# Sixteen expert tiles' outputs kept in memory and added to the tokens behind the last gather

**Profile.** The page is one execution under the profiler, slowest core; times in us unless marked ns, Lnnn a source line. Parts: engine busy times, 40 slices in busy tenths (PEclk is TensorE's granted clock), DMA queues, the critical chain, the costliest instruction groups (busy, mean ns, idle before and its releaser), DMA issues.

```text
span 2607.9 us, 36162 instructions
## 1 busy us (share of the span) xinstructions
PE 2065.3 (79%) x9654; PEld 1611.9 (62%) x9654; DVE 1222.8 (47%) x4360; ACT 681.6 (26%) x1545; POOL 1813.2 (70%) x1818
## 2 busy tenths in 40 slices
PE   1777778778888887977878887887877887987896
PEld 0334445566666666766566776766755766765785
DVE  6345446446446445536445545544635544634210
ACT  4001011213312322313213322322312312323342
POOL 1777777777777777777777777777777777773121
PEclk9677778889988988989888888988988888988898
DMA  8944343555555555554555555555555556454563
GB/s 298 325 121 118 111 150 110 169 173 167 166 176 151 171 168 170 151 176 139 175 170 160 160 170 168 152 168 171 168 172 145 157 164 190 128 164 134 159 197 84
DMA packets 205721, 428.08 MB, mean 164 GB/s; under 512 B 37264, under 2 KB 123408, under 8 KB 205520
## 3 DMA queue, kind: packets, MB, share of 16 engines
q0 software_dynamic: 96912, 237.85, 33.0%
q1 hardware_dynamic: 107456, 186.79, 21.8%
q10 hardware_dynamic: 1152, 1.06, 0.1%
HBM read 378.52 MB, written 47.03 MB: 163 GB/s over the span
## 4 chain that ended last, share of the span: by engine, by line
POOL 34%; PE 31%; DMA 14%; issue 14%; DVE 3%; ACT 1%; ACTq 1%; DVEq 0%; SPq 0%; POOLq 0%
POOL gathered L501 28%; DMA gathered<-normed_nodes,src_sb 14%; PE window L567 11%; PE down_bank L659 8%; PE up L648 7%; POOL expert_queues L513 3%; POOL out L523 3%; PE node L591 2%; PE node L609 1%; DVE select L788 1%; DMA w_all<-x 0%; ACT w_all L386 0%; PE node L584 0%; PE xt_bank L636 0%; DVE agg L820 0%
## 5 line engine op out<-in xcount | busy, mean ns | idle before, releaser
L501 POOL DMA_INDIRECT gathered<-normed_nodes,src_sb x1612 | 1551.2, 962 | 544.3 <-issue 504.4
L567 PE MATMUL window<-gathered,select 128*128 128x256 f32 x3224 | 1081.3, 452 | 446.3 <-DMA gathered<-normed_nodes,src_sb 365.7
L567 PEld LDWEIGHTS window<-gathered,select 128*128 128x128 f32 x3224 | 637.1, 220 | 751.7 <-issue 488.5
L788 DVE TENSOR_SCALAR select<-const,rel_sb,wgt_sb 128x128 f32<-128x128 f32 x1612 | 542.8, 364 | 950.0 <-PE window L567 920.0
L648 PEld LDWEIGHTS up<-xt,w_now 128*128 128x128 f32 x3296 | 428.3, 205 | 45.7 <-ACT xt L442 26.7
L648 PE MATMUL up<-xt,w_now 128*128 128x128 f32 x3296 | 431.1, 289 | 16.6 <-ACT xt L442 16.2
L659 PE MATMUL down_bank<-w_all,hid_t 128*128 x1648 | 413.9, 397 | 6.4 <-issue 3.7
L659 PEld LDWEIGHTS down_bank<-w_all,hid_t 128*128 128x128 f32 x1648 | 323.5, 200 | 64.7 <-issue 18.8
L453 ACT ACTIVATE hid_t<-up,small 128x128 f32<-128x128 f32 x824 | 235.6, 369 | 359.8 <-PE up L648 347.5
L523 POOL DMA_INDIRECT out<-y_sb,x_in x103 | 165.6, 1607 | 184.0 <-DVE y_sb L996 159.6
L442 ACT ACTIVATE xt<-xt_bank,small 128x128 f32<-128x128 f32 x206 | 83.7, 454 | 779.7 <-issue 652.6
(11 more groups left out here) (140 smaller groups left out, 1109.7 us busy)
## 6 DMA issues: line engine op xcount, KB each, us to landing
w_now<-expert_w SPq DMA_DIRECT2D x103, 1024.0 KB, 6.3
gathered<-normed_nodes,src_sb POOLq DMA_INDIRECT x1612, 2.8
x_in<-expert_queues SPq DMA_DIRECT2D x103, 129.0 KB, 3.9
bias<-expert_b SPq DMA_DIRECT2D x103, 128.0 KB, 6.2
w_all<-expert_w SPq DMA_DIRECT2D x8, 1024.0 KB, 16.5
w_all<-x SPq DMA_DIRECT2D x7, 896.0 KB, 11.8
normed_nodes<-w_all SPq DMA_DIRECT2D x7, 896.0 KB, 5.6
own_terms<-w_all SPq DMA_DIRECT2D x7, 896.0 KB, 12.3
```

Of the source, the lines that this page charges most:

```text
L501: pool.indirect_dma_start(gathered[:, n % RING, :], None, x_scratch, bass.IndirectOffsetOnAxis(ap=src_sb[:, n:n + 1], axis=0)).then_inc(s_ ...
L567: nc.tensor.matmul(window[i % 2][:, 0:D], select[:, n % SELS, :], gathered[:, n % RING, :], start=(n % WINDOW == 0), stop=(n + 1 == edge_s ...
L788: dve.tensor_scalar(select[:, n % SELS, :], iota, rel_sb[:, n:n + 1], wgt_sb[:, n:n + 1], ALU.is_equal, ALU.mult).then_inc(s_select, 1)
```

**Timings so far.**

| | before |
|---|---|
| median of three runs | 2608.62 us |
| the profiled execution | 2609.67 us |
| its span in the profile | 2607.9 us |
| TensorE matmuls busy | 2065.3 us (79%) |
| VectorE busy | 1222.8 us (47%) |
| ScalarE busy | 681.6 us (26%) |
| GpSimd busy | 1813.2 us (70%) |
| gathers on GpSimd | 1612, 962 ns each |
| adds of expert outputs on GpSimd | 103, 1607 ns each |

**Reference program.**

```python
msgs = v[src] * edge_weight[:, None]              # v: layernorm(x)
agg = segment_sum(msgs, dst)
h = relu(layer_norm((agg + epsilon * v) @ w1.T + b1, g1, beta1))
x = x + relu(layer_norm(h @ w2.T + b2, g2, beta2))
xt = layernorm(x)
probs = softmax(xt @ Wr + br)
top_p, top_idx = top_k(probs, 2)
weights = top_p / top_p.sum(-1, keepdims=True)
xe = layernorm(xt) * ln_g[e] + ln_b[e]            # for each expert e
y = gelu(xe @ W1[e] + b1[e]) @ W2[e] + b2[e]
x = x + sum over the two experts of weights * y
```

**Patch.** Sixteen expert tiles, spread evenly over those among the edge tiles, are held: their weighted output is stored from `y_sb` to a tensor in memory, `kept`, and their 128 token numbers are copied to `held_to`. Behind the last edge tile the stored outputs are loaded into the 16 buffers of `gathered`, and GpSimd adds them to the tokens from there: nine from the end of the edge tiles on, at a distance of 3.5 beats, and seven at every second expert tile behind that. The waits on the count of adds are split into adds made at once (`s_added`) and late ones (`s_late`); an add still waits for all adds issued before it.

```diff
+HELD = 16
+HELD_EARLY = 9
...
+        early = [j for j in range(self.SLOTS) if self.moe_beat[j] + 24 < self.ET]
+        self.held = [early[(2 * n + 1) * len(early) // (2 * HELD)] for n in range(HELD)]
+        late = [j for j in range(self.SURE) if self.pair_of[j] == self.NQ - 2 and self.tail[j] or self.pair_of[j] == self.NQ - 1]
+        self.held_beat = [self.ET + 1 + 3.5 * n for n in range(HELD_EARLY)]
+        self.held_beat += [self.moe_beat[late[2 * n + 1]] + 18 for n in range(HELD - HELD_EARLY)]
+
+    def held_before(self, j):
+        return sum(h < j for h in self.held)
+
+    def added_before(self, j):
+        return j - self.held_before(j)
...
                 if j >= X_RING:
-                    sp.wait_ge(s_added, 16 * (j - X_RING + 1))
+                    sp.wait_ge(s_yw, j - X_RING + 1)
+                    sp.wait_ge(s_added, 16 * plan.added_before(j - X_RING + 1))
...
+                if j in plan.held:
+                    yield plan.moe_beat[j] + 20
+                    k = plan.held.index(j)
+                    sp.wait_ge(s_yw, j + 1)
+                    sp.dma_start(kept[k * P:(k + 1) * P, :], y_sb[:, j % 2, :]).then_inc(s_kept, 16)
+
+            def bring_back(k):
+                yield max(ET, plan.held_beat[k] - 8) if k < RING else plan.held_beat[k] - 4
+                if k == 0:
+                    sp.wait_ge(s_partial, ET)
+                    sp.wait_ge(s_kept, 16 * HELD)
+                if k >= RING:
+                    sp.wait_ge(s_late, 16 * (k - RING + 1))
+                sp.dma_start(gathered[:, k % RING, :], kept[k * P:(k + 1) * P, :]).then_inc(s_back[k % RING], 16)
...
+            def others_done(j):
+                if j == 0:
+                    pool.wait_ge(s_pad, 16)
+                else:
+                    pool.wait_ge(s_added, 16 * plan.added_before(j))
+                if late:
+                    pool.wait_ge(s_late, 16 * late)
...
             def add_outputs(j):
                 pool.wait_ge(s_yw, j + 1)
                 pool.wait_ge(s_x1_stored, 16 * (plan.pair_of[j] + 1))
-                if j == 0:
-                    pool.wait_ge(s_pad, 16)
-                else:
-                    pool.wait_ge(s_added, 16 * j)
+                others_done(j)
...
             def tile_out(j):
+                nonlocal newest
                 yield plan.moe_beat[j] + (15 if plan.tail[j] else 23)
-                add_outputs(j)
+                if j not in plan.held:
+                    add_outputs(j)
+                newest = j + 1
+
+            def late_out(k):
+                nonlocal late
+                yield plan.held_beat[k]
+                pool.wait_ge(s_back[k % RING], 16 * (k // RING + 1))
+                others_done(newest)
+                pool.indirect_dma_start(out, bass.IndirectOffsetOnAxis(ap=held_to[:, k:k + 1], axis=0), gathered[:, k % RING, :], None,
+                                        compute_op=ALU.add).then_inc(s_late, 16)
+                late = k + 1
...
                 if j >= 2:
-                    dve.wait_ge(s_added, 16 * (j - 1))
+                    dve.wait_ge(s_added, 16 * plan.added_before(j - 1))
+                    if plan.held_before(j - 1):
+                        dve.wait_ge(s_kept, 16 * plan.held_before(j - 1))
                 y = y_sb[:, j % 2, :]
+                if j in plan.held:
+                    k = plan.held_before(j)
+                    dve.tensor_copy(held_to[:, k:k + 1], x_in[:, j % X_RING, D:D + 1].bitcast(I32))
```

More of the change, by code:

```diff
@@ L119, in gnn_moe @@
     base = nc.dram_tensor("own_terms", (NODES, D), F32, kind="Internal").ap()
+    kept = nc.dram_tensor("kept_outputs", (HELD * P, D), F32, kind="Internal").ap()
     queue = nc.dram_tensor("expert_queues", (E * CAP + P, ROW), F32, kind="Internal").ap()
@@ L205, in gnn_moe @@
         pad = sb("pad", [P, ROW])
+        held_to = sb("held_to", [P, HELD], I32)
         x_in = sb("x_in", [P, X_RING, ROW])
@@ L246, in gnn_moe @@
             "slot_rows_turned", "slot_rows_scaled", "up_ready", "gelu_ready", "down_ready", "down_biased", "slot_output_weighted", "slot_output_added"))
+        s_kept, s_back, s_late = sem("output_kept"), [sem(f"kept_output_loaded{r}") for r in range(RING)], sem("kept_output_added")
         block = ctx.enter_context(nc.Block())
@@ L362, in tile_loads @@
                 load_bias(j)
-            weave([pair(q) for q in range(NQ)] + [tile_loads(j) for j in range(plan.SURE)], lambda n: None, ET)
+                if j in plan.held:
[11 more added lines that the diff above has]
+                sp.dma_start(gathered[:, k % RING, :], kept[k * P:(k + 1) * P, :]).then_inc(s_back[k % RING], 16)
+            weave([pair(q) for q in range(NQ)] + [tile_loads(j) for j in range(plan.SURE)] + [bring_back(k) for k in range(HELD)], lambda n: None, ET)
             for j in range(plan.SURE, SLOTS):
@@ L514, in pair @@
                                                 rows[:, r, c, i, :], None).then_inc(s_sent[r], 16)
+            late = 0
+            def others_done(j):
[5 more added lines that the diff above has]
+                    pool.wait_ge(s_late, 16 * late)
             def add_outputs(j):
@@ L518, in add_outputs @@
                 pool.wait_ge(s_x1_stored, 16 * (plan.pair_of[j] + 1))
-                if j == 0:
-                    pool.wait_ge(s_pad, 16)
-                else:
-                    pool.wait_ge(s_added, 16 * j)
+                others_done(j)
                 pool.indirect_dma_start(out, bass.IndirectOffsetOnAxis(ap=x_in[:, j % X_RING, D:D + 1].bitcast(I32), axis=0), y_sb[:, j % 2, :], None,
                                         compute_op=ALU.add).then_inc(s_added, 16)
+            newest = 0
             def tile_out(j):
+                nonlocal newest
                 yield plan.moe_beat[j] + (15 if plan.tail[j] else 23)
-                add_outputs(j)
-            weave([pair(q) for q in range(NQ)] + [tile_out(j) for j in range(plan.SURE)], step, ET)
+                if j not in plan.held:
[9 more added lines that the diff above has]
+                late = k + 1
+            weave([pair(q) for q in range(NQ)] + [tile_out(j) for j in range(plan.SURE)] + [late_out(k) for k in range(HELD)], step, ET)
             pool.wait_ge(s_list, NQ)
@@ L536, in _ @@
                     add_outputs(j)
-                    pool.wait_ge(s_added, 16 * (j + 1))
+                    pool.wait_ge(s_added, 16 * plan.added_before(j + 1))
                 pool.wait_ge(s_list, NQ)
-            pool.wait_ge(s_added, 16 * plan.SURE)
+            pool.wait_ge(s_added, 16 * plan.added_before(plan.SURE))
+            pool.wait_ge(s_late, 16 * HELD)
         @block.tensor
```

**After the run.** Run time stayed within half a per cent, down by 0.31%.

The changed kernel took 2599.01 us, the median of eight runs (2594.79 to 2602.14); the kernel before took 2607.32 us on the same chip (eight runs, 2604.41 to 2608.72). The ratio is 0.9969, 95% interval 0.9958 to 0.9979: about 8 us (0.3%) faster, where 30 us were forecast. The profiled execution took 2595.89 us, with a span of 2593.8 us. These two lie 13.8 us apart (2609.67 and 2595.89 us) where the medians lie 8.3 us apart, so the traces overstate the gain by some 5 us.

A forecast was written before the change was run, and what follows sets the result against it. The prediction took GpSimd to bound the kernel where the change acts, with TensorE following the gathers. From 2608.6 us it took 31.7 us for sixteen adds and added 2 us for the added work: 2579 us, between 2572 and 2592 us.

The forecast's parts named there:

- GpSimd bounds the gather stretch, and each add taken out of it is worth 1.98 us: Gather stretch: GpSimd fills 498.5 of 500 us; sixteen adds leaving it save 16 x 1.98 = 31.7 us.
- TensorE kept up: Gather stretch: TensorE would be busy some 84% instead of 83%, so it should not become the limit.
- One add lands within 4.58 us, so three fit into two expert tiles of 7.5 us: Tail: an add lands within 4.58 us, so three adds of 4.6 us fit into two tiles of 7.5 us.
- the term of 2 us for all the added work: Added stores, loads, VectorE copies and late adds: little of it on the path, 2 us taken off the gain.
- The nine adds ahead of the tail would end in time for the last pair's scatter: Behind the gathers: nine late adds end near 2388 us, before the last pair's rows are ready near 2394 us.
- The way to slower, three adds that take longer than two expert tiles: Tail: adds landing in about 8 us make three take 24 us against 15, giving about 2640 us; slower had chance 0.07.

**Why the prediction was right in the gathers and wrong in the tail.**

The prediction was 2579 us, between 2572 and 2592; 2599.01 us were measured. Faster was forecast and came, but by 8.3 us where 30 were forecast.

- **GpSimd bounds the gather stretch, and each add taken out of it is worth 1.98 us: right, a little too small.** 31.7 us were forecast; the last gather came 34.0 us earlier, 2.1 us for each add, and what gave the other 2.3 us stays open. TensorE kept up: GpSimd's work and its 0.30 us pauses still fill 498.5 of 500 us.
- **One add lands within 4.58 us, so three fit into two expert tiles of 7.5 us: this step failed, and with it the term of 2 us for all the added work.** The 4.58 us were read from two adds at the very end of the kernel before (2577.07 and 2581.65 us), whose last 1 MB weight load was issued at 2563.59 us, 13.5 us ahead. In the tail of the changed kernel 21 steps of the chain took 6.5 us each, so three take 19.4 us against 15.0. VectorE then waits for an output buffer, TensorE waits for VectorE, and 23.2 of the 36.7 us by which the tail began earlier were given back: 15.6 us of waits, and some 7.6 us of slower matmuls behind them (behind the longest stop TensorE's granted clock was 0.50 of 2.4 GHz, and eight matmuls took 3.69 instead of 1.89 us).
- **Why adds are slower there.** The 1 MB weight loads run beside them, one for each tile. With the loads of the tail cut to 32 KB and all sixteen late adds kept, the adds took 4.4 to 6.0 us, 5.0 on average, TensorE's wait for VectorE fell from 16.3 to 0.7 us, and the kernel took 2569.88 us. The Trainium skill, in "DMA: Bandwidth & Descriptors", section "Issuing engines are not separate DMA queues", says that transfers of the sync, scalar and gpsimd engines run on the same 16 DMA engines and interleave; this case is in keeping with that (6.5 us for each add beside 1 MB loads, 5.0 us beside 32 KB ones), though no run shows whether the engines or the memory were what the two shared.
- **The nine adds ahead of the tail would end in time for the last pair's scatter: missed, at no cost.** They ended later than 2388 us, and the scatter came at 2404.57 instead of near 2394 us. With the seven tail adds left out it was as late (2404.79 us), and the kernel took 2573.32 us all the same; with the nine left out it came at 2390.11 us, and the tail began no earlier.
- **The way to slower, three adds that take longer than two expert tiles, was the right mechanism with too large a size.** It took 8 us for a landing and no slack; by its sum the measured 6.5 us would cost 7 x 4.4 = 31 us, and 23.2 us were lost, less than what the gathers gave. The prediction gave it a chance of 0.07 and its forecast went by 4.6 us.

The main cause of the measured outcome: sixteen adds taken out of the gather stretch gave 34 us, and seven of them, put one behind every second expert tile of the tail in a chain in which each add waits for the last to land, took most of that back. The kernel with them is 8.3 us faster than the one before; with those seven left out it took 2573.32 us, 33.4 us less than the kernel before in the same comparison, and with the seven kept but made to rows of their own, outside the chain (so that the tokens lack them), 2573.08 us.

**What to carry to other kernels.**

Work that is moved off a busy engine has to fit the place where it goes by its latency, not by the engine's idle time there: GpSimd was busy in 32.66 of 136 us of the tail (2410 to 2546 us), but a chain of dependent adds was nearly full already. Read the latency of a transfer from rows with the same traffic beside it; the quiet last rows of a trace show the quiet case alone. An add whose predecessor had long landed shows no wait, so only an upper bound of the landing can be read from its spacing: 7.5 us in the tail before, which left room for 7 us as well as for 4.6.

**What the runs showed of the hardware.**

With the seven adds left out and the weight loads whole, the chain of the remaining tile adds still waited on landings for much of the tail: an add at 2417.28 us was followed only at 2425.57, one at 2439.31 at 2446.51 us, 8.3 and 7.2 us. One add for each 7.5 us tile beside 1 MB of weights was thus near the limit here by itself, though TensorE didn't wait (0.7 us). And a stop of TensorE of 3.7 us cost more than itself: in the changed kernel the down product that ended such a stop at 2497.28 us began 5.46 us ahead of the next up product (2502.74 us), where the same stretch took 3.81 us at the full clock (2415.62 to 2419.43 us); the granted clock from 2497.20 to 2500.00 us was 0.70.
